# The feature map of an attention layer, summed on VectorE from PSUM instead of on GpSimd from SBUF

**Profile.** How to read it: one execution, slowest core, us unless ns; L and a number is a source line. 1 busy time by engine, 2 the same in 40 slices (tenths; PEclk the granted TensorE clock), 3 DMA queues, 4 the chain that set the end, 5 groups by cost and what they waited for, 6 DMA issues and landing times. The chain is left out here.

```text
span 3001.2 us, 73907 instructions
## 1 busy us (share of the span) xinstructions
PE 2662.8 (89%) x29889; PEld 1741.8 (58%) x29889; DVE 2272.2 (76%) x3983; ACT 1675.6 (56%) x2307; POOL 1130.2 (38%) x794
## 2 busy tenths in 40 slices
PE   5999999999999999999999579999999999999977
PEld 3666666666666666666666345555555555555543
DVE  5888888888888888888888467666677766666653
ACT  3555555555555555555555145555555555555554
POOL 5555555555555555555555111111111111111110
PEclk9999999999999999999999789999999999999988
DMA  1000000000000000000000300000000000000000
GB/s 51 7 7 5 7 7 7 7 7 7 7 7 7 7 7 7 7 5 7 7 7 5 90 9 20 18 18 18 18 15 18 18 18 18 18 18 18 19 5 8
DMA packets 54196, 41.99 MB, mean 14 GB/s; under 512 B 2987, under 2 KB 47574, under 8 KB 53846
## 3 DMA queue, kind: packets, MB, share of 16 engines
q1 hardware_dynamic: 53974, 38.48, 4.4%
HBM read 29.29 MB, written 8.39 MB: 13 GB/s over the span
## 5 line engine op out<-in xcount | busy, mean ns | idle before, releaser
L312 DVE TENSOR_TENSOR a_mem<-a_ps,a_mem 64x520 f32<-64x520 f32 x512 | 356.0, 695 | 124.6 <-PE a_ps L584 119.3
L1092 DVE TENSOR_REDUCE b_nm<-b_ps 128x2 f32<-128x1024 f32 (+6 forms) x432 | 394.6, 944 | 52.7 <-PE b_ps L1399 48.0
L379 POOL TENSOR_TENSOR a_rc<-a_rc,a_rn 128x1024 f32<-128x1024 f32 x128 | 301.1, 2373 | 247.5 <-DVE a_rn L254 247.4
L1265 ACT ACTIVATE b_PT<-b_ps 128x512 f32<-128x512 f32 (+1 forms) x768 | 351.7, 530 | 69.8 <-PE b_ps L1443 68.2
L534 PE MATMUL a_ps<-a_wqkv,a_xnT 128*128 128x512 f32 x768 | 349.3, 604 | 29.4 <-DVE a_on L133 28.7
L549 PE MATMUL a_ps<-a_mem,a_sT 128*32 128x130 f32 x8192 | 254.3, 277 | 69.4 <-issue 39.0
L584 PE MATMUL a_ps<-a_ubd,a_sk 128*64 128x260 f32 x2048 | 268.4, 391 | 35.1 <-issue 31.7
L549 PEld LDWEIGHTS a_ps<-a_mem,a_sT 128*32 128x32 f32 x8192 | 225.2, 111 | 92.8 <-issue 92.6
L1396 PE MATMUL b_ps<-b_KT,b_QT 128*128 128x512 bf16 (+3 forms) x1024 | 231.2, 306 | 36.2 <-DVE b_nm L1092 19.3
L1440 PE MATMUL b_ps<-b_QT,b_KT 128*128 128x512 bf16 (+3 forms) x1024 | 242.8, 307 | 20.3 <-DVE b_nm L1092 13.3
L534 PEld LDWEIGHTS a_ps<-a_wqkv,a_xnT 128*128 128x128 f32 x768 | 141.2, 191 | 201.8 <-issue 137.4
(11 more groups left out here) (167 smaller groups left out, 5729.7 us busy)
## 6 DMA issues: line engine op xcount, KB each, us to landing
b_w<-in_L_ffn_w_dram SPq DMA_DIRECT2D x64, 256.0 KB, 2.9
a_xin<-in_L_attn_a_x_dram SPq DMA_DIRECT2D x64, 64.0 KB
x_dram<-a_xout SPq DMA_DIRECT2D x64, 64.0 KB
out_dram<-b_x SPq DMA_DIRECT2D x16, 256.0 KB, 2.3
a_wqkv<-in_L_attn_a_w_qkv_dram SPq DMA_DIRECT2D x1, 1536.0 KB, 7.3
b_QT<-b_mT SPq DMA_DIRECT2D x64, 12.0 KB
a_cos<-in_rope_cos_a_dram SPq DMA_DIRECT2D x1, 512.0 KB, 8.1
a_sin<-in_rope_sin_a_dram SPq DMA_DIRECT2D x1, 512.0 KB, 8.3
```

Source lines behind the costliest of these rows:

```text
L312: last = nc.vector.tensor_tensor(m, ps[rows, b0:b0 + 2, 0:BG * MC].rearrange("p h (b m) -> p h b m", m=MC), m, ALU.add)
L379: nc.gpsimd.tensor_tensor(rc[:, i, :], rc[:, i, :], rn[:, i, :], ALU.add).then_inc((s_qr, s_kr)[i], 1)
L1092: nc.vector.tensor_reduce(nm[:, 0, c, h:h + nh].rearrange("p (b h) -> p b h", b=banks), S, AX.X, ALU.max, negate=True).then_inc(s_Sc, 1)
L1265: nc.scalar.activation(PT[:, h // HG % 2, h % HG, PT_AT[k]:PT_AT[k] + w], ps[:, head_bank(n_), 0:w], ACT.Exp, scale=float(DB) ** -0.5).the ...
```

**Old kernel.**

| what | value |
| --- | --- |
| median of 3 executions | 3007.27 us (3004.65 to 3007.33) |
| profiled execution, span from first to last instruction | 3001.2 us |
| profiled execution, mean granted TensorE clock | 0.979 |
| TensorE matmul busy | 2662.8 us (89%) |
| VectorE busy | 2272.2 us (76%) |
| ScalarE busy | 1675.6 us (56%) |
| GpSimd busy | 1130.2 us (38%) |

**Task.**

```python
def elu1(x):
    return jax.nn.elu(x) + 1.0
...
xn = (x - mu) / jnp.sqrt(var + 1e-05) * ln_g + ln_b
q, k, v = jnp.split(xn @ w_qkv, 3, axis=-1)
qr, kr = (rope(q, pos), rope(k, pos))
...
def step(carry, inp):                      # one segment of 32 tokens
    mem, z = carry
    q_s, k_s, v_s, qn_s, kn_s = inp
    scores = jnp.einsum('bhnd,bhmd->bhnm', q_s, k_s) * SCALE
    scores = jnp.where(mask, scores, -jnp.inf)
    sdpa = jnp.einsum('bhnm,bhmd->bhnd', jax.nn.softmax(scores, axis=-1), v_s)
    sq = elu1(qn_s)
    num = jnp.einsum('bhnk,bhkv->bhnv', sq, mem)
    den = jnp.einsum('bhnk,bhk->bhn', sq, z)[..., None]
    out = beta * num / (den + 1e-06) + (1.0 - beta) * sdpa
    sk = elu1(kn_s)
    prev_v = jnp.einsum('bhnk,bhkv->bhnv', sk, mem) / jnp.einsum('bhnk,bhk->bhn', sk, z)[..., None]
    mem = mem + jnp.einsum('bhnk,bhnv->bhkv', sk, v_s - prev_v)
    z = z + sk.sum(axis=2)
    return ((mem, z), out)
```

**Patch.** For each of q and k the kernel before has three ScalarE passes (`Relu(-x)`, `Relu(x)` and the exponential) and one GpSimd addition of the last two. After, ScalarE makes `Relu(-x)` and, directly behind it, the exponential; VectorE makes `max(x, 0) + exp(...)` in one instruction that reads x from PSUM, behind the rope products of the same tensor. The rope products wait for `Relu(-x)` in place of `Relu(x)`. In ScalarE's order the exponentials now stand before `spread_u` and `keep_oT`. The transposes of the roped tensor also wait for the feature map of that tensor, as they overwrite its PSUM banks.

```diff
--- before.py
+++ after.py
@@ -106,7 +106,6 @@
         s_rq, s_rk = sem("a_rq_s"), sem("a_rk_s")
         s_qr, s_kr = sem("a_qr_s"), sem("a_kr_s")
         s_nq, s_nk = sem("a_nq_s"), sem("a_nk_s")
-        s_relu = [sem("a_reluq_s"), sem("a_reluk_s")]
         s_exq, s_exk, s_sq, s_sk = sem("a_exq_s"), sem("a_exk_s"), sem("a_sq_s"), sem("a_sk_s")
         s_tqr, s_tkr, s_tsq, s_tsk = sem("a_tqr_s"), sem("a_tkr_s"), sem("a_tsq_s"), sem("a_tsk_s")
         s_qrT, s_krT, s_sqT, s_skT = sem("a_qrT_s"), sem("a_krT_s"), sem("a_sqT_s"), sem("a_skT_s")
@@ -245,7 +244,7 @@
             def rope_products(i, s, t):
                 src = wide(2 * i)
                 cos, sin = cosb[:, s, :], sinb[:, s, :]
-                dve.wait_ge(s_relu[i], t + 1)
+                dve.wait_ge((s_nq, s_nk)[i], t + 1)
                 nc.vector.tensor_tensor(heads(rc[:, i, :]), heads(src), cos.unsqueeze(1).broadcast_to([P, HA, DA]), ALU.mult)
                 for e in range(2):
                     def every(ap, k):
@@ -253,6 +252,11 @@
                     sn = sin.rearrange("p (d e) -> p d e", e=2)[:, :, e].unsqueeze(1).broadcast_to([P, HA, DA // 2])
                     last = nc.vector.tensor_tensor(every(rn[:, i, :], e), every(src, 1 - e), sn, ALU.mult)
                 last.then_inc((s_rq, s_rk)[i], 1)
+
+            def elu(i, t, par):
+                dve.wait_ge((s_exq, s_exk)[i], t + 1)
+                nc.vector.scalar_tensor_tensor(sk[:, par, :] if i else sq[:], wide(2 * i), 0.0, ex[:, i, :],
+                                               ALU.max, ALU.add).then_inc((s_sq, s_sk)[i], 1)
 
             def softmax_head(t):
                 S = ps[:, 2, :].rearrange("p (h m) -> p h m", m=SEG)
@@ -325,7 +329,9 @@
                 row_stats(t + 1, g + 1, s)
                 dve.wait_ge(s_late, LATE_ALL)
                 rope_products(0, s, t)
+                elu(0, t, g % 2)
                 rope_products(1, s, t)
+                elu(1, t, g % 2)
                 make_xhat(t + 1, g + 1)
                 row_stats(t + 2, g + 2, s)
                 softmax_head(t)
@@ -348,7 +354,9 @@
                 transpose_p(t)
                 spread_u(t)
                 rope_products(0, sn, tn)
+                elu(0, tn, gn % 2)
                 rope_products(1, sn, tn)
+                elu(1, tn, gn % 2)
                 add_mem(t, g, 0)
                 add_x(t, g, s)
                 add_mem(t, g, 1)
@@ -377,14 +385,6 @@
             def rope_sum(i, t):
                 pool.wait_ge((s_rq, s_rk)[i], t + 1)
                 nc.gpsimd.tensor_tensor(rc[:, i, :], rc[:, i, :], rn[:, i, :], ALU.add).then_inc((s_qr, s_kr)[i], 1)
-
-            def elu(i, t, par):
-                pool.wait_ge(s_relu[i], t + 1)
-                pool.wait_ge((s_exq, s_exk)[i], t + 1)
-                pool.nop(nofuse=True)
-
-                to = sk[:, par, :] if i else sq[:]
-                nc.gpsimd.tensor_tensor(to, ex[:, i, :], to, ALU.add).then_inc((s_sq, s_sk)[i], 1)
 
             def scale_p(t):
                 pool.wait_ge(s_prs, t + 1)
@@ -408,8 +408,6 @@
                 layernorm_scale(t + 1, g + 1)
                 rope_sum(0, t)
                 rope_sum(1, t)
-                elu(0, t, g % 2)
-                elu(1, t, g % 2)
                 layernorm_scale(t + 2, g + 2)
                 scale_p(t)
                 pool.wait_ge(s_fill, 3 + BG)
@@ -421,8 +419,6 @@
                 make_u(t, g)
                 rope_sum(0, tn)
                 rope_sum(1, tn)
-                elu(0, tn, gn % 2)
-                elu(1, tn, gn % 2)
                 if ahead == 2:
                     layernorm_scale(tn + 2, (g + 3) % NG)
                 scale_p(tn)
@@ -438,12 +434,9 @@
                 act.wait_ge(s_xT, t + 1)
                 nc.scalar.activation(xnT[:], ps[:, 3, 0:P], ACT.Identity, bias=bcol[:], scale=gcol[:]).then_inc(s_xnT, 1)
 
-            def relus(i, t, par):
+            def negative_exp(i, t):
                 act.wait_ge((s_q, s_k)[i], t + 1)
                 nc.scalar.activation(ex[:, i, :], wide(2 * i), ACT.Relu, scale=-1.0).then_inc((s_nq, s_nk)[i], 1)
-                nc.scalar.activation(sk[:, par, :] if i else sq[:], wide(2 * i), ACT.Relu).then_inc(s_relu[i], 1)
-
-            def negative_exp(i, t):
                 act.wait_ge((s_nq, s_nk)[i], t + 1)
                 nc.scalar.activation(ex[:, i, :], ex[:, i, :], ACT.Exp, scale=-1.0).then_inc((s_exq, s_exk)[i], 1)
 
@@ -480,11 +473,9 @@
 
             def stage_a(t, g, s):
                 keep_xnT(t)
-                relus(0, t, g % 2)
-                relus(1, t, g % 2)
-                keep_v(t, g % 2)
                 negative_exp(0, t)
                 negative_exp(1, t)
+                keep_v(t, g % 2)
                 act.wait_ge(s_fill, 3 + BG)
                 keep_ropes(t)
                 keep_xnT(t + 1)
@@ -498,12 +489,10 @@
 
             def both(t, g, s, tn, gn, sn, ahead):
                 keep_v(tn, gn % 2)
-                relus(0, tn, gn % 2)
-                relus(1, tn, gn % 2)
+                negative_exp(0, tn)
+                negative_exp(1, tn)
                 spread_u(t)
                 keep_oT(t)
-                negative_exp(0, tn)
-                negative_exp(1, tn)
                 keep_ropes(tn)
                 keep_eluT(0, tn)
                 if ahead:
@@ -587,10 +576,10 @@
 
             def transpose_rope(i, t):
                 pe.wait_ge((s_qr, s_kr)[i], t + 1)
+                pe.wait_ge((s_sq, s_sk)[i], t + 1)
                 transposes(rc[:, i, :], 2 * i, (s_tqr, s_tkr)[i])
 
             def transpose_elu(i, t, g):
-                pe.wait_ge((s_sq, s_sk)[i], t + 1)
                 transposes(sk[:, g % 2, :] if i else sq[:], 0, (s_tsq, s_tsk)[i])
 
             def scores(t):
```

**Effect.** Slower: a run takes 3.8% more time than it did.

The kernel after takes 3120.32 us (median of 4 executions, 3114.83 to 3126.06) against 3006.53 us before (3004.65 to 3007.33): a ratio of 1.038, with a 95% interval of 1.0363 to 1.0398. It is slower by 113.8 us. The profiled execution after is the longest of the four, 3126.06 us with a span of 3124.2 us, so the two profiles lie 123.0 us apart.

A forecast was written before the change was run, and what follows sets the result against it. VectorE's queue up to the residual addition was taken to bound each attention step: two passes, 2.28 us, less the 0.51 us wait give 1.8 us, times 63 is 113 us slower. Forecast 3120 us, range 3090 to 3138 us.

The forecast's parts named there:

- The step is set by VectorE's queue up to its residual addition: First attention layer's pipelined steps: VectorE works gapless but for 0.51 us until the residual addition; TensorE's second update half starts then.
- The length of a pass: VectorE, ahead of the residual addition: each added 128x1024 PSUM pass takes 1.14 us, two lengthen the queue by 2.3 us.
- What the queue swallows: VectorE's waits: only 0.51 us ahead of the gate absorbs added work; 1.28 us behind moves along, leaving 1.8 us per step.
- the rival, in which the later waits swallow the passes: TensorE's order sets the step; TensorE and ScalarE waits of 1.8 and 0.7 us swallow 2.3 us: 3005 us, within 0.2% 3%.
- ScalarE's new order: Exponentials before spread of u and copy of oT: four passes, two dependent, a few tenths later, ending before VectorE's queue.
- What was removed: Off the path: two GpSimd additions of 2.4 us each, wanted by transposes after the gate, and one ScalarE pass per tensor.
- The later k rope products: They come 1.1 us later; GpSimd sum ends near 812.2 us, transposes near 813.2, ahead of the new gate near 813.8.
- The sum over steps: Attention layer: 63 steps at 1.8 us each, 113 us in all.

**Why the prediction was right.**

The main cause of the slowdown, 3006.5 to 3120.3 us, is that in each step of the attention layer (one tile of tokens, 63 such steps) two more VectorE passes stand in front of VectorE's residual addition, for which TensorE's second half of the memory update waits. That residual addition is called the gate below. With the two passes alone added to the kernel before, ScalarE and GpSimd left as they were, the kernel took 3123.3 us; with the passes alone taken out of the kernel after, it took 3031.6 us.

- **The step is set by VectorE's queue up to its residual addition.** The prediction read this from a queue without a gap but for a wait of 0.51 us. It held for added work: one reduction of 1.21 us more ahead of the residual addition cost 50 us (3003.6 to 3053.5 us), and the same one right behind it, where VectorE waits anyway, cost nothing (2998.6 us). That also refutes the reading that VectorE's work costs its length wherever it stands. The prediction did not say that TensorE's own transposes ended at 812.17 us, just before the gate let it go on at 812.19 us: both set the step of the kernel before, and only the added passes made VectorE's queue the longer one, with TensorE idle for 0.78 us before the gate.
- **The length of a pass.** Taken as 1.14 us from one start to the next, by the nearest product from PSUM; the new passes took 1.13 us, with 1.21 us each from start to end. The Trainium skill's page "VectorE: DVE Perf Modes", section on the TRN2 errata, has (N + 151) / 0.96 ns for a float32 `tensor_tensor`, an estimate of 1224 ns for 1024 elements; the trace agrees within 1% with 1213 and 1215 ns for this fused form reading PSUM.
- **What the queue swallows.** The prediction let the two passes fill the wait of 0.51 us and let the wait of 1.28 us move along, as it begins behind the gate. After the change the first wait is gone and the second is 1.28 us still, so the rival, in which the later waits swallow the passes, did not happen. An ordinary step went from 25.11 to 26.91 us: 1.80 us, the 1.8 us of the sum.
- **ScalarE's new order is off the path.** The prediction said a few tenths, hidden by the longer VectorE queue. With the VectorE passes taken out it showed, 0.35 us per ordinary step and 24 us in all; with them in, the change costs no more than the passes alone. In the kernel after, the exponential, which needs the result of the pass before it, starts 1.06 us behind that pass (802.31 to 803.37 us); before, the four `Relu` passes started 0.91 us apart (801.21 to 802.12). The needed result need not be the reason: the spread of u started 1.07 us behind the k pass before (803.93 to 805.00), whose result it does not need. The Trainium skill's page "ScalarE: Activation LUTs", section "What ACT_TABLE_LOAD costs", has back-to-back passes overlap by about 93 ns; the trace shows 1.02 - 0.91 = 0.11 us for the `Relu` passes, and no overlap of the exponential with the pass before it.
- **What was removed was worth nothing here.** The prediction put GpSimd's two additions and ScalarE's pass per tensor off the path. The additions of 2.37 us and the passes are gone in the kernel after, and still it is as fast, within the intervals, as the kernel that keeps them all and has the two extra passes (ratios 1.038 and 1.0382 to the kernel before).
- **The later k rope products are off the path.** The prediction let their GpSimd sum and the transposes end before the new gate, by 0.6 us. After the change the sum ended at 813.17 us and the transposes at 814.31 us, 0.64 us before the residual addition ended at 814.95 us. The lone reduction ahead of the gate, which leaves the rope products and their sums as early as before, cost 50 us all the same.
- **The sum over steps was less exact than its total.** The forecast gave all 63 steps the same 1.8 us. In the profiles 49 steps grew by 84.0 us (1.71 us each; the 25.11 us of most steps before was 25.24 in some), and the 14 in which the loop turns by 39.3 us, 2.81 us each and not 1.8. So the layer grew by 123 us there, 10 us above the forecast 113 us. The medians differ by 113.8 us; the profiled execution after is the longest of four that spread over 11 us. That 3120 us met 3120.3 us so closely is in part luck. Of the further 1 us that a turn of the loop costs, 0.6 us is in VectorE's wait for TensorE's read of the memory (2.5 us on average before, 3.1 us after). Why was not tried and stays open. The turn averaged 30.21 us with the two passes alone added, 28.26 us with the passes taken out of the kernel after, 28.69 us with the reduction ahead of the gate and 27.32 us with it behind.

**What to carry to other kernels.**

Before work is moved to an engine, find in one step the instruction of that engine on which another engine waits, and add up the waits ahead of it. In this kernel only these absorbed work placed ahead of that instruction, and the wait behind it did not. Here 0.51 us stood ahead and 1.28 us behind, and 1.2 us of work was free behind and cost 0.65 us per ordinary step ahead. Taking work off an engine that is no party to that hand-over, here GpSimd's 4.7 us a step, paid nothing. And look at when the waiting engine itself arrives: here it arrived as the gate opened, so the runs show what added work costs and not what removed VectorE work would give.

**What the runs showed of the hardware beyond the expected.**

- A VectorE pass of 128x1024 with both operands in SBUF, beside a GpSimd addition with both operands in SBUF, took 2.47 us on average (57 instances) where a pass with one operand in PSUM takes 1.21 us, and GpSimd's addition went from 2.37 to 3.36 us. Placed ahead of the first memory addition, beside GpSimd's rope sums, the same pass took 1.34 us on average, and GpSimd bore the loss: in one step its pair of rope sums took 5.69 us (2.39 and 3.34 us) in place of 4.71 us. The times of both steps fit one reading, that the instruction which began first kept its length and the other finished that much later. Behind the gate the pass began while GpSimd's q addition ran (819.41 to 821.77 us) and ended 1.08 us after it; the k addition began beside the pass and took 3.36 us. Ahead of the gate the pass began 0.24 us before the q sum ended (805.51 and 805.75 us), and the k sum began beside the pass and took 3.34 us. The Trainium skill's page "GPSIMD Engine Reference", section "Specifications", says that GpSimd shares its SBUF interfaces with VectorE and contends with VectorE instructions that have two SBUF inputs; both runs agree, and a reduction with one SBUF input (1.21 us, GpSimd busy beside it) and the change's pass with one PSUM input show no such loss: GpSimd's rope sums took 2364 ns each after the change and 2373 before.
- With a reduction of 1.21 us added behind the residual addition the kernel was 0.16% faster than without (interval 0.9973 to 0.9996). The steps of the layer do not account for these 5 us: in the profiles they took 1611.8 us in all with the reduction and 1610.8 us without. Where the difference comes from was not tried.
